# Second attention pass on four 64 by 64 tiles of TensorE instead of one block-diagonal product

**Trace summary.** One profiled execution on the slowest core, in us unless ns is written; L12 is line 12 of the kernel. 1 busy time (PEld: TensorE's weight loads), 2 busy tenths in 40 slices (PEclk: granted clock), 3 DMA queues, 4 the chain that ended last, 5 costly groups with the idle time before them and its releaser, 6 DMA issues.

```text
span 1827.6 us, 51784 instructions; the slowest of 8 cores (1817.3 to 1827.6 us)
## 1 busy us (share of the span) xinstructions
PE 1676.4 (92%) x19776; PEld 1491.1 (82%) x19820; DVE 1270.9 (70%) x3087; ACT 1561.5 (85%) x3137; POOL 1246.4 (68%) x2155
## 2 busy tenths in 40 slices
PE   0599989999999989999999998999999999999998
PEld 0376679999977669999987767999997766899998
DVE  5696676766688676667669767676668967666654
ACT  0488879999788979999978897999988887999995
POOL 3255668888645668878845566888874566788884
PEclk9899999999999999999999999999999999999998
DMA  8600015555510003555640001555552000233332
GB/s 236 167 1 1 24 37 151 145 145 146 153 47 1 1 24 91 152 143 146 159 127 6 1 1 36 131 157 152 154 137 80 2 1 1 48 89 83 76 87 74
DMA packets 250922, 155.95 MB, mean 85 GB/s; under 512 B 10932, under 2 KB 242356, under 8 KB 250676
## 3 DMA queue, kind: packets, MB, share of 16 engines
q1 hardware_dynamic: 249280, 152.22, 31.5%
q10 hardware_dynamic: 1396, 0.41, 0.2%
HBM read 71.71 MB, written 33.55 MB: 58 GB/s over the span
## 4 chain that ended last, share of the span: by engine, by line
PE 62%; ACT 15%; POOL 6%; issue 6%; DMA 4%; SPq 4%; DVE 3%; POOLq 0%; DVEq 0%; ACTq 0%
PE ps L1199 59%; DMA p<-t 4%; ACT t L636 3%; PE ps L1251 3%; POOL t L529 3%; SPq L318 2%; ACT yb L713 2%; ACT pt L676 2%; ACT t L680 2%; ACT xb L641 2%; ACT tspr L645 1%; POOL t1r L535 1%; SPq L315 1%; POOL xn L516 1%; ACT xn L690 1%
## 5 line engine op out<-in xcount | busy, mean ns | idle before, releaser
L1199 PE MATMUL ps<-dn_t,yb 128*128 128x64 f32 (+1 forms) x4096 | 628.1, 256 | 0.0
L1199 PEld LDWEIGHTS ps<-dn_t,yb 128*128 128x128 f32 x4096 | 586.9, 191 | 1.9 <-issue 1.4
L1199 PE MATMUL ps<-up,xn 128*128 128x266 f16 x1536 | 409.1, 278 | 7.7 <-DVE xn L1079 4.3
L529 POOL TENSOR_TENSOR t<-pt,t 128x266 f16<-128x266 f32 x480 | 327.6, 682 | 118.4 <-ACT t L680 113.5
L713 ACT ACTIVATE yb<-ps,bias_b 128x532 f32<-128x532 f32 x512 | 363.9, 711 | 29.1 <-PE ps L1199 22.8
L286 DVE TENSOR_SCALAR yb<-yb 128x532 f32<-128x532 f32 x512 | 248.7, 486 | 160.0 <-ACT yb L713 158.7
L482 POOL TENSOR_TENSOR xh<-xh,pt 128x512 f32<-128x512 f32 x124 | 204.3, 1649 | 102.8 <-DVE pt L945 102.8
L1199 PE MATMUL ps<-up_a,t 128*128 128x138 f16 x1920 | 254.1, 223 | 12.9 <-DMA p<-t 12.8
L472 POOL COPY xn<-xh 128x448 f32<-128x448 f32 x128 | 122.9, 960 | 203.0 <-PE ps L1199 144.8
L1199 PE MATMUL ps<-up_b,p 128*128 128x138 f16 x1920 | 254.0, 223 | 0.0
L1199 PEld LDWEIGHTS ps<-up,xn 128*128 128x128 f16 x1536 | 221.5, 145 | 13.1 <-DVE xn L1079 5.6
(11 more groups left out here) (174 smaller groups left out, 3819.8 us busy)
## 6 DMA issues: line engine op xcount, KB each, us to landing
xc<-in_x SPq DMA_DIRECT2D x64, 512.0 KB, 4.8
xh<-in_x SPq DMA_DIRECT2D x60, 512.0 KB, 5.7
p<-t SPq DMA_DIRECT2D x240, 128.0 KB, 2.5
out<-xh SPq DMA_DIRECT2D x60, 512.0 KB, 3.7
t<-t SPq DMA_DIRECT2D x120, 128.0 KB, 2.5
xn<-in_x SPq DMA_DIRECT2D x8, 512.0 KB, 4.9
xh<-in_x SPq DMA_DIRECT2D x8, 256.0 KB, 3.1
out<-xh SPq DMA_DIRECT2D x8, 256.0 KB, 2.6
```

The source lines that it names most:

```text
L529: nc.gpsimd.tensor_tensor(t1[:, par, 1, i, :], t1w[i % 2], t1[:, par, 0, i, :], ALU.subtract).then_inc(s_t1, 1)
L1199: return nc.tensor.matmul(o, l, r, start=start, stop=stop, skip_group_check=share)
```

**Starting point.**

| | before |
|---|---|
| time, median of 3 runs | 1832.46 us (1831.65 to 1832.71) |
| profiled execution | 1829.37 us, span of its slowest core 1827.6 us |
| spans of the 8 cores | 1817.3 to 1827.6 us |
| mean granted TensorE clock | 0.990 to 0.994 of full speed |
| TensorE products / weight loads busy | 1676.4 us (92%) / 1491.1 us (82%) |
| ScalarE / VectorE / GpSimd busy | 1561.5 us (85%) / 1270.9 us (70%) / 1246.4 us (68%) |
| `z` products (`ps<-gaug,p`) | 1024 instructions, 275 ns median |

**Task.**

```python
xh = x.reshape(B, 8, 64, S)                      # 8 heads of 64 channels, S = 128 * 128
A  = einsum('mi,bhis->bhms', Wa, xh) + ba[:, None]
Bm = einsum('ni,bhis->bhns', Wb, xh) + bb[:, None]
V  = einsum('ni,bhis->bhns', Wv, xh) + bv[:, None]
G  = einsum('bhms,bhns->bhmn', A, softmax(Bm, axis=-1))
Z  = einsum('bhmn,bhns->bhms', G, softmax(V, axis=2))
x  = x + Z                                       # x was normalised by groups ahead of the products
x  = x + filters(group_norm(x))                  # up by 2, leaky ReLU, clip, down by 2
```

**Change tried.**

`z` is made by head. Of each 128 pixels, two halves of 64 (`rows`) go to the two halves of the output partitions, and each head's 64 channels (`d`) are contracted alone with that head's 64 by 65 part of `gaug`. That is four products of 64 by 64 by 65 where there was one of 128 by 128 by 130. Head h writes PSUM bank h, with the four groups of 65 columns side by side; before, a bank held both heads of two groups. VectorE reads the same numbers in the new layout.

```diff
+        HALVES = [slice(0, HEAD), slice(HEAD, P)]
...
-        z_ps = [ps[:, i:i + 2, :].rearrange("p b (w n) -> p (b w) n", w=2) for i in (2, 4)]
+        z_ps = [ps[:, i:i + 2, 0:WB * (HEAD + 1)].rearrange("p h (w n) -> p w h n", w=WB) for i in (2, 4)]
...
-                nc.vector.reciprocal(rinv[par][:].rearrange("p w h -> p (w h)"),
-                                     z_ps[par][:, :, HEAD:HPU * (HEAD + 1):HEAD + 1]).then_inc(s_zn, 1)
+                nc.vector.reciprocal(rinv[par][:], z_ps[par][:, :, :, HEAD]).then_inc(s_zn, 1)
                 dve.wait_ge(s_zn, bb + 1)
-                zv = z_ps[par][:, :, 0:HPU * (HEAD + 1)].rearrange("p w (h m) -> p w h m", h=HPU)[:, :, :, 0:HEAD]
+                zv = z_ps[par][:, :, :, 0:HEAD]
...
                     for w in range(WB):
-                        last = mm(z_ps[par][:, w, 0:HPU * (HEAD + 1)], ev_[par][:, w * H:(w + 1) * H],
-                                  gaug[:].rearrange("p h m -> p (h m)"), True)
+                        for q, rows in enumerate(HALVES):
+                            for h, d in enumerate(HALVES):
+                                last = mm(z_ps[par][rows, w, h, :], ev_[par][d, w * H + q * HEAD:w * H + (q + 1) * HEAD],
+                                          gaug[d, h, :], w == 0, True, share=True)
                     last.then_inc(s_zz, 1)
```

**Effect.** Run time stayed within half a per cent, down by 0.47%.

The changed kernel takes 0.9953 of the time before, with a 95% interval of 0.9936 to 0.9971: 8.6 us less (5.3 to 11.7 us) of 1828 us. The prediction was 1817 us, 15 us less than the 1832 us that its author had. The median of all its 18 executions is 1822.19 us, and 1828.36 us for the 18 of the kernel before; both medians hold some executions in which one die ran at a lower clock, the ratio does not.

A forecast was written before the change was run, and what follows sets the result against it. It took the second pass to be bound by TensorE and ScalarE alternating; 0.45 us saved less 0.20 us per pair, over 64 pairs, gives 16 us and a forecast of 1817 us, range 1802 to 1880 us.

The forecast's parts named there:

- TensorE and ScalarE alternate on the path, with one z on it in each pair of blocks.: Second pass: per 5.5 us pair of blocks, 19 TensorE instructions, one z's 8 products included, hold the path for 2.66 us.
- A faster z can bring at most the 0.48 us per pair in which ScalarE waits.: ScalarE's idle time ahead of the exponential, 0.48 us per pair, caps the gain at 64 x 0.48 = 31 us.
- If the four tiles run at once, z's 0.90 us halve, 0.45 us off the path.: Second pass z: four tiles running at once halve TensorE's 0.90 us, taking 0.45 us off the path per pair; an assumption.
- Entering and leaving costs 0.20 us per z.: Each z loses 0.20 us of overlap around the small tiles, estimated from 0.16 us by which one product outlasts its distance.
- The sum.: 0.45 us off the path less 0.20 us charged leaves 0.25 us per pair, 64 x 0.25 = 16 us.
- The other block's z has slack, and VectorE reads as many elements.: The other block's z has 0.30 us of slack ahead of the subtraction; VectorE reads as many elements as before.
- If the 32 loads and products follow each other, 1877 us.: Without overlap in z: 0.5 us per pair on the path, 0.2 us beyond slack, 64 x 0.7 = 45 us.

**Why the prediction was right in direction and too large by a term.**

It forecast 15 us less and the kernel took 8.6 us less (5.3 to 11.7 us); the measured time lies in its range, and the mechanism held. The main cause of the outcome: products on different small tiles run at once, so the products of one z (one block of the second pass) take 0.46 us (eight sets of four, 0.058 us each) in place of 0.89 us (eight products, 0.112 us each). Entering and leaving the small tiles costs 0.25 us per z, so that 0.17 us reaches the path in each pair of blocks. The term that was sized wrong is that pause: it was put at 0.20 us.

- **"TensorE and ScalarE alternate on the path, with one z on it in each pair of blocks."** Right. The chain of waits kept its pieces, and TensorE's went from 2.66 to 2.50 us, which takes a pair from 5.54 to 5.38 us. But z delays more than the one exponential behind it on the queue: with z moved behind the subtraction that this exponential waits for, the old product still held the pair at 5.29 us, against 5.08 us for the small tiles.
- **"A faster z can bring at most the 0.48 us per pair in which ScalarE waits."** The runs agree: with small tiles and z moved behind the subtraction, ScalarE no longer waits for TensorE, and the pair stops at 5.08 us, 0.46 us below the kernel before.
- **"If the four tiles run at once, z's 0.90 us halve, 0.45 us off the path."** The assumption held, as the order of the products shows. With neighbouring products on different tiles, four of them start every 0.058 us; with the four products of one tile in a row it is one product every 0.058 us on that tile, and the kernel took 3.2% more than the changed one. A block's z needs 8 x 0.058 = 0.46 us and saves 0.43 us where the sum had 0.45 us. The Trainium skill, "TensorEngine Tiling (Array Packing)", Key Properties, says that different tiles load and multiply in parallel; these two orders agree with it.
- **"Entering and leaving costs 0.20 us per z."** This is the term that was too small. In the trace of the changed kernel it is 0.14 us on entry (z starts 1.01 us instead of 0.92 us after the value product, and its first step is 0.05 us longer than the others) and 0.11 us on exit (0.17 us where a set needs 0.058 us), 0.25 us in all, and on neither side is a weight load hidden under the product before it. A second measure agrees: with one extra full-array product in the middle of z, a block's z took 0.24 us more than with the same product on a small tile, and the kernel 16 us more. The estimate had been taken from the overlap of two full-array products, 0.16 us, and no row of the kernel before shows a change of tiles. The same section of the Trainium skill says that a change of tiling mode drains TensorE; the runs fit that in the pause and in the weight loads, though they do not show whether the array was empty.
- **The sum.** 0.89 us for z goes to 0.46 + 0.25 us, which leaves 0.18 us per pair in place of 0.25 us. The timeline has 0.17 us (1.81 to 1.64 us), and 64 pairs make 11 us in place of 16 us. The second passes were 4 x 2.8 = 11.2 us shorter, the timed runs 8.6 us. Of the 0.08 us that each pair fell short, some 0.06 us is the pause and 0.02 us the products.
- **"The other block's z has slack, and VectorE reads as many elements."** Both right. Off the path z only lengthens TensorE's wait for the spread maxima, and VectorE's read of z took 691 ns in both layouts.
- **"If the 32 loads and products follow each other, 1877 us."** This did not come about as the change orders its loops. It is close to what the other order does: 1.0274 of the kernel before is 1.0274 x 1828 = 1878 us.

**What to carry to other kernels.**

A block-diagonal float32 product can be cut into four small-tile products, but the loop must send neighbouring products to different tiles: the same products in the other order made this kernel 2.7% slower than before, where these make it 0.5% faster. Count one exit and one entry, 0.25 us here, for each stretch of small tiles, and make stretches long: with a z of 0.89 us, 0.25 of the 0.43 us that the tiles saved went there. Where two engines wait for each other in turn, work that is moved behind the product the other one waits for can still delay the next one, so price a change by the period of the pair.

**What the runs showed of the hardware that was not expected.**

A float32 product of 65 columns on a 64 by 64 tile, with its load, starts 0.058 us after the one before it on the same tile, whichever order the tiles are taken in. With the tiles in turn all four do so side by side, four times the rate. With one tile's eight in a row the next tile begins after five of them have started, and the mean is 0.043 us a product. A mean alone hides this: 0.043 us against 0.0155 us (z's 0.48 us over 31 steps) looks like 2.8 times.

The two kernels with z moved were 14 and 11 us shorter in their second passes and only about 2 us in all. Their profiled executions have a lower granted clock, 0.979 to 0.990 with the small tiles and 0.984 to 0.989 with the old z, against 0.991 to 0.995 for the changed kernel. One place where it falls is just behind the second pass. The stretches there on core 2, with the small tiles and z moved (us; busy us of TensorE products, its loads, VectorE, ScalarE, GpSimd; granted clock; DMA share; GB/s):

```profile
645.00:650.00 5.00, 3.76 (x49) 1.79 (x48) 4.93 (x12) 1.39 (x3) 3.08 (x4) 1.00 0.17 69
650.00:655.00 5.00, 3.93 (x86) 2.93 (x84) 4.12 (x13) 1.98 (x2) 3.19 (x2) 1.00 0.01 3
655.00:660.00 5.00, 3.63 (x19) 2.37 (x20) 3.96 (x16) 2.43 (x4) 0.00 (x0) 0.67 0.00 2
```

and the same place of the changed kernel on core 0:

```profile
650.00:655.00 5.00, 4.65 (x110) 2.80 (x104) 4.90 (x12) 2.19 (x4) 3.14 (x3) 1.00 0.42 161
655.00:660.00 5.00, 3.47 (x56) 2.48 (x54) 4.36 (x15) 1.97 (x2) 3.23 (x2) 1.00 0.00 0
660.00:665.00 5.00, 2.72 (x23) 2.14 (x24) 3.96 (x14) 2.62 (x5) 0.00 (x0) 1.00 0.01 2
```

In the first, TensorE was busy 3.76 us of one stretch of 5 us and 3.93 us of the next, and then a part of the third ran at 1.2 GHz instead of 2.4 GHz; in the second it was busy 4.65, 3.47 and 2.72 us and the clock stayed at 2.4 GHz. The 14 filler products of 266 columns there (nothing reads them; they keep TensorE busy) take 2.85 us in the first kernel and 1.75 us in the second:

```profile
656.27 2.85 PE L1199 MATMUL ps<-up 128*128 128x266 f16 x14
```

```profile
661.08 1.75 PE L1199 MATMUL ps<-up 128*128 128x266 f16 x14
```

Averaged over the eight cores, with the small tiles and z moved, everything outside the second passes took 1494 us, against 1479 us in the changed kernel, 15 us more, about what the second passes had gained. The mean granted clock fell from 0.993 to 0.985. By an estimate from these figures, the part that is missing from full clock, 0.7% and then 1.5% of a mean span of 1808 us, grew from 13 to 27 us, 14 us more. With the old z moved, everything outside took 1487 us against 1481 us, and the clock fell from 0.993 to 0.988. The clock fell inside second passes too: with the small tiles a unit then took up to 79.9 us in place of 77.7 us. So the size of the missing gain is that of the clock's fall; that the clock is its cause fits these numbers and was not tested. Why the clock falls more often when the pass is shorter was not tried, and stays open.
